# A six-stage decoder kernel: loading the causal attention's weights in the combining stage, and ranking experts with one comparison per pair

## The chip, the cores and the metric

The kernel runs on 1 core of a Trainium2 chip, as one program. The metric is the device time of one execution in microseconds (us); of several executions the median counts. TensorE (PE) multiplies matrices, VectorE (DVE), ScalarE (ACT) and GpSimd (POOL) work element by element, and SyncE (SP) issues nearly all of the transfers between the device memory and the on-chip memory.

## The reference

The program is a post-norm decoder of two layers on 8 sequences of 256 tokens with 512 features, 2048 tokens in all. Every stage adds to the residual `x` and normalises it:

```
x = layernorm(x + sparse_attention(x))
x = layernorm(x + recurrence(x, ctx))
x = layernorm(x + mixture_of_experts(x))      # 16 experts, the best 4 of each token, and a shared one
x = layernorm(x + causal_attention(x))
x = layernorm(x + cross_attention(x, ctx))
x = layernorm(x + feed_forward(x))
```

Two pieces matter here. The router of the mixture:

```
probs = softmax(x @ gate_w.T)                 # 2048 x 16
vals, idx = top_k(probs, 4)                   # of equal values the lower index goes first
w = vals / sum(vals)
```

And the projections of the causal attention, in which queries and keys are turned by a fixed rotation before they are normalised: `q = q * cos + swapped(q) * sin`. As the rotation depends on the feature alone, it can be put into the weights: `wq * cos + wq_swapped * sin`, and likewise for the keys and the biases.

## The kernel before, in words

The residual stays in on-chip memory the whole time, as 128 partitions by 4 chunks of features by 2048 tokens. The stages are blocks of code, one after the other. At the end of a block all engines meet at a barrier, so a block takes as long as its last engine. Within a block each engine has its own list of instructions, in the order of the code, and waits on semaphores; a helper `step` puts a wait behind a DVE instruction for that instruction's own end.

**The router** (`route`). PE computes the 16 logits of each token and turns them so that a token lies on a partition; 2048 tokens are then 128 partitions by 16 groups (`NTOK`). DVE makes the softmax `p` (128 x 16 x 16) and ranks the experts: L1043 compares all pairs by "greater" (128 x 4096 results), L1044 by "equal", L1045 multiplies the second with a constant table in which the other expert has the lower index, L1048 adds the two, L1049 sums over the other expert, which gives the rank. L1050 makes the mask of the best four, L1054 picks the ranks 0 to 3, and L1056 to L1060 make the shares. From L1064 on DVE works out where each token goes, from sums that PE makes of the mask; the block ends with DVE's L1102. Beside that, ACT copies the tokens' rows twice (L1004 and L1005, once for each of the 16 groups), and POOL subtracts the one from the other (L1026, 16 instructions, each of which waits for ACT's two copies of its group).

**Experts** then take 47 routed tiles and 8 shared ones through the FP4 weights and add the results to rows in device memory. **combine** loads these rows (eight transfers, L1516), turns them on PE (L1526) and adds them to the residual on DVE (L1534).

**The norm behind it** (`layer_norm` with layer 2) centres (L186), squares (L231), averages on PE and scales (L197) the residual in four tiles. While it runs, SP issues the loads of the causal attention's weights (`load_next`: the table of the rotation, then `wq`, `wqr`, `bq`, `bqr`, and so on to `bo`), and POOL folds the rotation into them (`prepare_next`, L1569 to L1574 for q and again for k, each waiting for its loads). As POOL's folding is part of the norm's block, the causal attention's block starts when both the norm and the folding are done; its PE waits for `folded` and for the last weights as well.

The order of the transfers is that of SP's list: all of them are issued on one queue. What lies behind one another there is given by the code alone.

Of the kernel before, what the change touches and what calls it, by code (L numbers as in the profile page):

```python
# [13 lines left out]
ALU = mybir.AluOpType  # L14
ACT = mybir.ActivationFunctionType
AX = mybir.AxisListType
# [34 lines left out]
           ("head8", 8), ("blk16", P), ("expert_lt", 256),  # L51
# [15 lines left out]
def constants():  # L67
# [3 lines left out]
    def put(name, value):  # L71
        a, b = COL[name]
        c[:, a:b] = value
# [11 lines left out]
    e = np.arange(E_ROUTED)  # L85
    put("expert_lt", (e[None, :] < e[:, None]).reshape(1, 256))
# [34 lines left out]
def bc(ap, axis, shape):  # L121
    return ap.unsqueeze(axis).to_broadcast(shape)
# [777 lines left out]
def route(nc, g, a):  # L900
# [3 lines left out]
    with ExitStack() as ctx:  # L904
        def sb(name, shape, dt=F32):
            return ctx.enter_context(nc.sbuf_tensor("r_" + name, shape, dt))

        def sem(name):
# [6 lines left out]
        big = [sb(f"big{i}", [P, NTOK, E, E]) for i in range(2)]  # L915
# [28 lines left out]
            sem(n) for n in ("mask_ready", "counted", "blocks_ready", "rows_ready", "tokens_ready", "rows_found"))  # L944
        x_turned, x_scaled, x_high, x_low, stored, iota_ready, shares_ready = (
# [74 lines left out]
        @block.gpsimd  # L1020
        def _(pool):
            pool.memset(shares[:, :, E:32], FP8_GAIN * X_GAIN).then_inc(shares_ready, 1)
            for n in range(NTOK):
                pool.wait_ge(x_scaled, n + 1)
                pool.wait_ge(x_high, n + 1)
                pool.tensor_tensor(rows[:, n, 1, :], scaled[:, n, :], rows[:, n, 0, :], ALU.subtract)\  # L1026
                    .then_inc(x_low, 1)

        @block.vector
        def _(dve):  # L1030
            step = Chain(dve, step_sem)
            full, small = [P, NTOK, E, E], [P, NTOK, E]
# [9 lines left out]
            other, mine = bc(p[:, :, :], 2, full), bc(p[:, :, :], 3, full)  # L1042
            dve.tensor_tensor(big[0][:, :, :, :], other, mine, ALU.is_gt)  # L1043
            step(dve.tensor_tensor(big[1][:, :, :, :], other, mine, ALU.is_equal))  # L1044
            step(dve.tensor_tensor(big[1][:, :, :, :].rearrange("p n e f -> p n (e f)"),  # L1045
                                   big[1][:, :, :, :].rearrange("p n e f -> p n (e f)"),
                                   bc(g.const("expert_lt"), 1, [P, NTOK, E * E]), ALU.mult))
            step(dve.tensor_tensor(big[0][:, :, :, :], big[0][:, :, :, :], big[1][:, :, :, :], ALU.add))  # L1048
            step(dve.tensor_reduce(rank[:, :, :], big[0][:, :, :, :], AX.X, ALU.add))  # L1049
# [449 lines left out]
def combine(nc, g):  # L1499
    NTOK, GROUP = T // P, 2  # L1500
    with ExitStack() as ctx:
# [9 lines left out]
        @block.sync  # L1511
        def _(sp):
            rows = g.sum_dram[0:T, :].rearrange("(n p) f -> p n f", p=P)
            for i, s in enumerate(landed):
                part = slice(i * GROUP, (i + 1) * GROUP)
                sp.dma_start(mixed[:, part, :], rows[:, part, :]).then_inc(s, 16)  # L1516

# [1042 lines left out]
def decoder(nc, a, out, stop=99):  # L2560
    with ExitStack() as ctx:
# [40 lines left out]
        def mixture():  # L2602
            with ExitStack() as inner:
                g.rows = inner.enter_context(nc.sbuf_tensor("moe_rows", [P, N_ROUTED * HALVES], I32))
                g.expert_of = inner.enter_context(nc.sbuf_tensor("moe_expert_of", [1, N_ROUTED], I32))
                route(nc, g, a)
                experts(nc, g, a)
                combine(nc, g)

        def causal():  # L2610
            with ExitStack() as inner:
                load, fold = causal_weights(nc, g, a, inner)
                layer_norm(nc, g, g.xt, g.xt, 2, load_next=load, prepare_next=fold)
                causal_attention(nc, g, a)
# [134 lines left out]
```

## Time and profile before

| What | Value |
|---|---|
| median of 3 runs | 2637.74 us (2634.4 to 2638.51) |
| the profiled execution's own time | 2634.15 us |
| its span | 2632.2 us |
| PE, DVE, ACT, POOL busy | 2009.7, 1850.9, 1297.3, 945.4 us |
| the router's block | from about 610 to 696 us of the span |
| combine | from about 1356 to 1372 us |
| the norm behind it | from about 1372 to 1419 us |

The span runs from the first to the last instruction; the execution's own time is 1.95 us longer. Busy time is summed over the whole program, and no engine is busy throughout: what a part of the change is worth has to be read in its own block, from the engine that ends the block.

### The profile page before, as it was taken

How to read it: one execution, taken by the hardware profiler on the slowest of the kernel's cores; microseconds unless marked ns; L12 is line 12 of the kernel's file. 1: busy time of each engine (PE TensorE's matmuls, PEld its weight loads, DVE VectorE, ACT ScalarE, POOL GpSimd, SP SyncE). 2: the span in 40 equal slices, each digit the busy share in tenths (PEclk: the TensorE clock that was granted, in tenths of full speed). 3: DMA queues.
4: the chain of work that ended last, by engine and by line, in shares of the span. 5: the costliest groups of instructions: out<-in, count | busy, mean ns of one | idle time of the engine just before them, and what ended most of it. 6: DMA issues, size and time to landing. Idle time of an engine off the chain costs nothing. (4 is left out here: it accounts for less than half of the span.)

```text
span 2632.2 us, 33369 instructions
## 1 busy us (share of the span) xinstructions
PE 2009.7 (76%) x12104; PEld 1245.7 (47%) x12139; DVE 1850.9 (70%) x2514; ACT 1297.3 (49%) x2147; POOL 945.4 (36%) x547
## 2 busy tenths in 40 slices
PE   2888765025499999999956799988994776699985
PEld 1456642012376666666633566753542332244442
DVE  4249984986777888888843465554443997999976
ACT  0013322655386776776713232325554875466656
POOL 1014443213246777877725222224101000444330
PEclk8988877557699999999988899998997898899998
DMA  3225655001538999999951000002335330000001
GB/s 145 64 102 189 219 199 221 0 0 33 194 111 265 265 276 271 259 271 277 255 144 63 1 1 1 1 27 102 96 96 181 133 111 1 0 1 1 0 1 64
DMA packets 119668, 305.52 MB, mean 116 GB/s; under 512 B 29521, under 2 KB 49489, under 8 KB 115794
## 3 DMA queue, kind: packets, MB, share of 16 engines
q1 hardware_dynamic: 98450, 252.58, 26.3%
q0 software_dynamic: 21056, 50.84, 10.1%
q8 instruction: 95, 1.56, 0.2%
q14 instruction: 67, 0.55, 0.1%
HBM read 215.67 MB, written 88.77 MB: 116 GB/s over the span
## 5 line engine op out<-in xcount | busy, mean ns | idle before, releaser
L1330 PE MATMUL x_group<-x_xt,x_gu 128*128 128x256 f16 x2640 | 362.0, 275 | 33.4 <-DVE x_part L1441 17.9
L1441 DVE SCALAR_TENSOR_TENSOR x_part<-x_group,x_scale,x_part 128x256 f32<-128x256 f32 x660 | 286.5, 474 | 94.9 <-ACT x_part L1383 84.0
L1296 POOL TENSOR_TENSOR x_part<-x_part 128x512 f32<-128x512 f32 x165 | 236.0, 1430 | 169.5 <-DVE x_part L1441 168.7
L1330 PEld LDWEIGHTS x_group<-x_xt,x_gu 128*128 128x128 fp8e4 x2640 | 229.4, 98 | 140.6 <-issue 60.0
L1383 ACT ACTIVATE x_part<-x_group,x_scale 128x256 f32<-128x256 f32 x660 | 264.5, 472 | 10.8 <-PE x_group L1330 10.6
L2440 POOL TENSOR_TENSOR f_part<-f_part 128x1024 f32<-128x1024 f32 x44 | 120.5, 2738 | 187.6 <-DVE f_part L2467 187.6
L158 PE MATMUL mean_n<-residual,const_tables 128*128 128x512 f32 x160 | 78.7, 647 | 139.8 <-PEq L765 104.1
L1776 POOL TENSOR_TENSOR c_pt<-c_pt,const_tables 128x1024 f32<-128x1024 f32 x32 | 75.8, 2369 | 255.7 <-ACT c_pt L1750 255.7
L2338 PE MATMUL f_group<-f_x_hi,f_raw 128*128 128x512 f16 x352 | 138.7, 394 | 33.0 <-DVE f_part L2467 25.7
L1287 POOL DMA_INDIRECT mixed_rows<-x_y,moe_rows x94 | 150.1, 1597 | 32.0 <-issue 20.1
L1347 PE MATMUL x_y_ps<-x_d_hi,x_h_hi 128*128 128x512 f32 x330 | 157.8, 478 | 2.7 <-ACT x_y L1405 1.8
L1396 ACT ACTIVATE x_h_hi<-x_h 128x256 fp32r<-128x256 f32 x165 | 68.8, 417 | 166.6 <-DVE x_h L1449 141.0
L2204 ACT ACTIVATE z_pt<-z_s 128x1024 f32<-128x1024 f32 x128 | 119.2, 1063 | 51.2 <-PE z_s L2175 51.0
L2467 DVE SCALAR_TENSOR_TENSOR f_part<-f_group,f_scale,f_part 128x512 f32<-128x512 f32 x176 | 124.0, 742 | 26.3 <-ACT f_part L2389 22.2
L1454 DVE TENSOR_TENSOR x_h_lo<-x_h,x_h_hi 128x256 fp32r<-128x256 f32 x165 | 138.2, 837 | 0.5 <-ACT x_h_hi L1396 0.5
L2338 PE MATMUL f_group<-f_x_lo,f_raw 128*128 128x512 f16 x352 | 138.1, 392 | 0.0
L2389 ACT ACTIVATE f_part<-f_group,f_scale 128x512 f32<-128x512 f32 x176 | 110.8, 678 | 43.6 <-PE f_group L2338 43.5
L1347 PE MATMUL x_y_ps<-x_d_lo,x_h_hi 128*128 128x512 f32 x330 | 130.8, 396 | 0.0
L1347 PE MATMUL x_y_ps<-x_d_hi,x_h_lo 128*128 128x512 f32 x330 | 129.4, 392 | 0.0
L231 ACT ACTIVATE squares_n<-centred_n 128x2048 f32<-128x2048 f32 x24 | 45.7, 1905 | 150.1 <-DVE centred_n L186 150.1
L158 PEld LDWEIGHTS mean_n<-residual,const_tables 128*128 128x128 f32 x160 | 32.8, 208 | 182.8 <-issue 182.8
L2352 PE MATMUL f_y<-f_h_hi,f_w_hi 128*128 128x512 f32 x176 | 105.1, 597 | 3.2 <-DVE f_h_lo L2479 2.2
(332 smaller groups left out, 4993.2 us busy)
## 6 DMA issues: line engine op xcount, KB each, us to landing
x_d_hi<-down_hi SPq DMA_DIRECT2D x50, 768.0 KB
x_d_lo<-down_lo SPq DMA_DIRECT2D x50, 768.0 KB
x_gu<-codes_gu SPq DMA_DIRECT2D x50, 384.0 KB
p_w<-d_s SPq DMA_DIRECT2D x17, 768.0 KB, 7.7
down_hi<-p_hi SPq DMA_DIRECT2D x17, 768.0 KB, 3.9
down_lo<-p_lo SPq DMA_DIRECT2D x17, 768.0 KB, 6.3
aux<-ct SPq DMA_DIRECT2D x2, 4096.0 KB, 15.3
cross_values<-y_v_out SPq DMA_DIRECT2D x16, 512.0 KB, 2.8
```

The source lines that it names most:

```text
L158: mm = pe.matmul(mean_ps[t % 2][:, :], g.const("mean"), tile(src, t)[:, c, :], start=c == 0, stop=c == C - 1)
L1287: pool.indirect_dma_start(out=g.sum_dram, out_offset=bass.IndirectOffsetOnAxis(ap=g.rows[:, at:at + 1], axis=0), in_=y[u][:, k, :], in_off ...
L1296: pool.tensor_tensor(x[:, 0, :, :], x[:, 0, :, :], x[:, 1, :, :], ALU.add).then_inc(summed, 1)
L1330: mm = pe.matmul(group_ps[s % 2][:, q, :], codes[:, q, col:col + P], xt[u][:, k, q, :], start=k == 0, stop=k == 1)
L1347: mm = pe.matmul(y_ps[half][:, :], x[u][:, k, rows], w[v][:, k, :], start=k == 0 and i == 0, stop=k == G_I - 1 and i == 2)
L1383: act.activation(part[n % PARTS][:, q, o % 2, :], group_ps[s % 2][:, q, :], ACT.Copy, scale=scale[v][:, o, q:q + 1]).then_inc(ev_act, 1)
L1441: dve.scalar_tensor_tensor(x, group_ps[s % 2][:, 2 + q, :], scale[v][:, o, 2 + q:3 + q], x, ALU.mult, ALU.add).then_inc(ev_dve, 1)
L1454: dve.tensor_tensor(h_lo[j % 2][:, n % G_I, :], h[n % 2][:, :], h_hi[j % 2][:, n % G_I, :].bitcast(F32), ALU.subtract).then_inc(h_ready, 1)
L2204: act.activation(pt[n % RING_P][:, :, :, :], s_ps[n % 3][:, :, :, :], ACT.Exp, scale=HDX ** -0.5)\
L2338: mm = pe.matmul(group_ps[c][:, :], codes[:, n, C * k + c, :], x[t % 2][:, c, :], start=i == 0, stop=i == 1)
L2440: pool.tensor_tensor(x[:, 0, :, :], x[:, 0, :, :], x[:, 1, :, :], ALU.add).then_inc(summed, 1)
L2467: dve.scalar_tensor_tensor(x, group_ps[c][:, :], scale[:, N % G_F, k, c:c + 1], x, ALU.mult, ALU.add)\
```

## The change

1. The eight loads of `combine` are followed on SP by the loads of the causal attention's weights. These buffers are therefore laid out before `combine`, which moves from the function `mixture` to the function `causal`. The norm gets no `load_next` any more; POOL's folding stays in it.
2. The ranks come from 30 comparisons. For expert `e` the experts before it are compared by "greater or equal" and those behind it by "greater", each with the value of `e` of the same token. The results go straight to one table, `beats`, whose diagonal is never written; POOL sets the table to zero at the start of the block, and DVE waits for that once. The comparison by "equal", the multiplication and the addition go, as does the second big table.
3. The constant table of the lower index (256 columns) goes, and with it 256 of the columns that the first transfer of the program loads.

```diff
-           ("head8", 8), ("blk16", P), ("expert_lt", 256),
+           ("head8", 8), ("blk16", P), 
...
-        big = [sb(f"big{i}", [P, NTOK, E, E]) for i in range(2)]
+        beats = sb("beats", [P, NTOK, E, E])
...
+            pool.memset(beats[:, :, :, :], 0.0).then_inc(cleared, 1)
             pool.memset(shares[:, :, E:32], FP8_GAIN * X_GAIN).then_inc(shares_ready, 1)
...
-            other, mine = bc(p[:, :, :], 2, full), bc(p[:, :, :], 3, full)
-            dve.tensor_tensor(big[0][:, :, :, :], other, mine, ALU.is_gt)
-            step(dve.tensor_tensor(big[1][:, :, :, :], other, mine, ALU.is_equal))
-            step(dve.tensor_tensor(big[1][:, :, :, :].rearrange("p n e f -> p n (e f)"),
-                                   big[1][:, :, :, :].rearrange("p n e f -> p n (e f)"),
-                                   bc(g.const("expert_lt"), 1, [P, NTOK, E * E]), ALU.mult))
-            step(dve.tensor_tensor(big[0][:, :, :, :], big[0][:, :, :, :], big[1][:, :, :, :], ALU.add))
-            step(dve.tensor_reduce(rank[:, :, :], big[0][:, :, :, :], AX.X, ALU.add))
+            dve.wait_ge(cleared, 1)
+            for e in range(E):
+                for f, op in ((slice(0, e), ALU.is_ge), (slice(e + 1, E), ALU.is_gt)):
+                    if f.stop > f.start:
+                        other = p[:, :, f]
+                        last = dve.tensor_tensor(beats[:, :, e, f], other, bc(p[:, :, e], 2, [P, NTOK, f.stop - f.start]), op)
+            step(last)
+            step(dve.tensor_reduce(rank[:, :, :], beats[:, :, :, :], AX.X, ALU.add))
...
-def combine(nc, g):
+def combine(nc, g, load_next):
...
                 sp.dma_start(mixed[:, part, :], rows[:, part, :]).then_inc(s, 16)
+            load_next(sp)
...
-                combine(nc, g)
...
                 load, fold = causal_weights(nc, g, a, inner)
-                layer_norm(nc, g, g.xt, g.xt, 2, load_next=load, prepare_next=fold)
+                combine(nc, g, load)
+                layer_norm(nc, g, g.xt, g.xt, 2, prepare_next=fold)
```

What DVE has in a row at the ranks, before (a row is line, operation, output<-inputs and the shape of the output; `r_p` is the softmax, `r_big` the two tables):

```order
L1040 TENSOR_TENSOR r_p<-r_p,r_m 128x256
L1043 TENSOR_TENSOR r_big<-r_p 128x4096
L1044 TENSOR_TENSOR r_big<-r_p 128x4096
L1045 TENSOR_TENSOR r_big<-r_big,const_tables 128x4096
L1048 TENSOR_TENSOR r_big<-r_big 128x4096
L1049 TENSOR_REDUCE r_rank<-r_big 128x256
L1050 TENSOR_SCALAR r_mask<-r_rank 128x256
```

And now, the first of the 30 comparisons (`r_beats` is the new table):

```order
L1040 TENSOR_TENSOR r_p<-r_p,r_m 128x256
L1047 TENSOR_TENSOR r_beats<-r_p 128x16x15
L1047 TENSOR_TENSOR r_beats<-r_p 128x16
L1047 TENSOR_TENSOR r_beats<-r_p 128x16x14
L1047 TENSOR_TENSOR r_beats<-r_p 128x16x2
L1047 TENSOR_TENSOR r_beats<-r_p 128x16x13
```

Four instructions with 4096 elements on a partition have become 30 with 16 to 240; the widths 1 to 15 stand there twice each, 3840 elements in all. The sum over the other expert and all that follows are as before.

What SP has in a row at the end of the mixture, before (`m_mixed` are the rows that combine adds; a branch stands at the border of a block):

```order
L1516 DMA m_mixed<-mixed_rows 128x2x512 x8
L1501 UNCONDITIONAL_BRANCH
L252 UNCONDITIONAL_BRANCH
L1551 DMA c_rope<-rope 128x1024
L1555 DMA c_wq<-wq 128x2048
L1555 DMA c_wqr<-wqr 128x2048
L1557 DMA c_bq<-bq 128x4
L1557 DMA c_bqr<-bqr 128x4
L1555 DMA c_wk<-wk 128x2048
```

And now:

```order
L1516 DMA m_mixed<-mixed_rows 128x2x512 x8
L1552 DMA c_rope<-rope 128x1024
L1556 DMA c_wq<-wq 128x2048
L1556 DMA c_wqr<-wqr 128x2048
L1558 DMA c_bq<-bq 128x4
L1558 DMA c_bqr<-bqr 128x4
L1556 DMA c_wk<-wk 128x2048
```

The thirteen loads have moved ahead of the border between combine and the norm, straight behind the eight loads of the rows, in an unchanged order among themselves.

## Rows read from the trace of the kernel before

**Rows 1.** The page's first line.
```profile
span 2632.2 us, 33369 instructions
```

**Rows 2.** Timeline of DVE in the router (start us, us, engine, line, operation, out<-in).
```profile
632.65 5.33 DVE L1043 TENSOR_TENSOR r_big<-r_p 128x4096 f32<-128x4096 f32 x1
...
653.90 4.42 DVE L1049 TENSOR_REDUCE r_rank<-r_big 128x256 f32<-128x4096 f32 x1
658.36 1.11 DVE L1050 TENSOR_SCALAR r_mask<-r_rank 128x256 f32<-128x256 f32 x1
659.50 4.60 DVE L1054 TENSOR_SCALAR r_pick<-r_rank 128x256 f32<-128x256 f32 x4
664.14 1.25 DVE L1056 TENSOR_TENSOR r_p<-r_p,r_mask 128x256 f32<-128x256 f32 x1
...
667.72 0.41 DVE L1064 COPY r_total<-r_count 128x256 f32<-128x256 f32 x1
```

**Rows 3.** Timeline of POOL in the router: the whole, then single instructions.
```profile
632.54 34.98 POOL L1026 TENSOR_TENSOR r_rows<-r_scaled,r_rows 128x512 f16<-128x512 f32 x16 [22.03 <-ACT r_rows L1005]
...
638.96 5.34 POOL L1026 TENSOR_TENSOR r_rows<-r_scaled,r_rows 128x512 f16<-128x512 f32 x1
...
655.95 1.15 POOL L1026 TENSOR_TENSOR r_rows<-r_scaled,r_rows 128x512 f16<-128x512 f32 x1
657.06 1.15 POOL L1026 TENSOR_TENSOR r_rows<-r_scaled,r_rows 128x512 f16<-128x512 f32 x1
```

**Rows 4.** Timeline of DVE in the router once POOL has ended.
```profile
669.22 0.43 DVE L1069 TENSOR_TENSOR r_running<-r_running,r_total 128x256 f32<-128x256 f32 x1
669.56 0.28 DVE L1070 TENSOR_REDUCE r_tiles<-r_over 128x16 f32<-128x128 f32 x1
...
670.10 0.17 DVE L1072 TENSOR_TENSOR r_base<-r_ends,r_tiles 128x16 f32<-128x16 f32 x1
...
671.59 1.23 DVE L1076 TENSOR_TENSOR r_picked<-r_pick,r_place 128x1024 f32<-128x1024 f32 x1
```

**Rows 5.** Timeline of the router: ACT's last second copy, PE's counts of the mask.
```profile
648.83 0.62 ACT L1005 ACTIVATE r_rows<-r_x 128x512 f16<-128x512 f32 x1
...
659.52 2.07 PE L990 MATMUL r_count<-r_mask,const_tables 128*128 128x256 f32 x4 [11.48 <-DVE r_mask L1050]
```

**Rows 6.** Timeline of POOL at the program's start.
```profile
7.60 3.51 POOL L327 MEMSET values<- 128x4096 f32 x1
```

**Rows 7.** Timeline around the end of combine: SP's issues, PE's first and last turns.
```profile
1356.58 4.20 SPq L1516 DMA_DIRECT2D m_mixed<-mixed_rows  x8
...
1360.38 5.82 PE L1526 MATMUL m_turn<-const_tables,m_mixed 128*128 128x128 f32 x32 [25.23 <-DMA m_mixed<-mixed_rows]
...
1370.47 1.09 PE L1526 MATMUL m_turn<-const_tables,m_mixed 128*128 128x128 f32 x8 [0.20 <-DMA m_mixed<-mixed_rows]
1372.72 0.35 SPq L1551 DMA_DIRECT2D c_rope<-rope  x1
```

**Rows 8.** Transfers by line in 1372.5 to 1395 us (KB each, median us to landing).
```profile
c_bqr<-bqr SPq DMA_DIRECT2D x1, 2.0 KB, 7.7
```

**Rows 9.** Timeline of the norm: POOL's first and last folding, DVE's last scaling, PE's next block.
```profile
1382.45 4.53 POOL L1569 TENSOR_TENSOR c_wq<-c_wq,c_rope 128x2048 f32<-128x2048 f32 x1 [35.55 <-DMA c_bqr<-bqr]
...
1403.10 6.32 DVE L197 TENSOR_TENSOR residual<-centred_n,rs_n 128x2048 f32<-128x2048 f32 x2 [2.46 <-ACT rs_n L243]
...
1414.16 4.49 POOL L1574 TENSOR_TENSOR c_wk<-c_wk,c_wkr 128x2048 f32<-128x2048 f32 x1
1419.23 8.62 PE L1625 MATMUL c_work<-residual,c_wq 128*128 128x256 f32 x32 [16.44 <-PEq L130]
```

**Rows 10.** The program's start: the first transfer, and DVE's first instruction.
```profile
const_tables<-consts SPq DMA_DIRECT2D x1, 1128.5 KB, 5.1
...
19.15 0.15 DVE L346 CAST fp_shifts<-const_tables 128x1 int32<-128x1 f32 x1 [19.15 <-DMA residual<-xt]
```

More of the change, by code:

```diff
@@ L84, in constants @@
     put("blk16", (p[:, None] // 16 == p[None, :] // 16) / 16.0)
-    e = np.arange(E_ROUTED)
-    put("expert_lt", (e[None, :] < e[:, None]).reshape(1, 256))
     freq = (np.float32(10000.0) ** (-(np.arange(0, D, 2, dtype=np.float32) / np.float32(D)))).astype(np.float32)
@@ L944, in route @@
             sem(n) for n in ("mask_ready", "counted", "blocks_ready", "rows_ready", "tokens_ready", "rows_found"))
+        cleared = sem("cleared")
         x_turned, x_scaled, x_high, x_low, stored, iota_ready, shares_ready = (
@@ L1031, in _ @@
             step = Chain(dve, step_sem)
-            full, small = [P, NTOK, E, E], [P, NTOK, E]
+            small = [P, NTOK, E]
             chosen = [P, NTOK, K, E]
```

## The prediction

> **What bounds the kernel now.** I read the page first, then the timeline of each of the three blocks that the change touches, engine by engine, and for the loads the table of transfers. The span is 2632.2 us [rows 1]; no single engine fills it, so the question in each block is which engine ends it.
>
> In the router DVE ends the block: its instructions follow one another without a gap from 632.65 on. The four with 4096 elements take 21.25 us together (632.65 to 653.90), the sum 4.42, and from 658.36 to 667.72, 9.36 us, pass with mask, picks and shares, although these are small: the mask alone took 1.11 us, the four picks 1.15 each, a product of 256 elements 1.25 [rows 2]. After 667.5 a product of the same 256 elements takes 0.43 us, 16 elements 0.17 and 1024 elements 1.23 [rows 4]. That is 0.155 us and a further 1/960 us for each element of a partition, and an instruction that need not wait for the one ahead starts 0.09 us before that one's record ends (669.22 to 669.56 is 0.34 for 256 elements).
>
> What differs is POOL. Its 16 subtractions run from 632.54 to 667.52. One that meets a comparison of DVE lasts 5.34 us, and one beside DVE's sum starts 1.11 us after the one before (655.95, 657.06) [rows 3]. Beside the picks the distance is that of the picks, 4.64/4 = 1.16 [rows 2]. So the two engines take turns: 4096/960 = 4.27 and some 1.03 of POOL give the 5.3 us of a comparison, and a pick gets in once for each subtraction. A small DVE instruction pays a whole turn of POOL, as long as POOL has one left, and the sum (one input) pays none.
>
> At the end of the mixture the order is: the rows' loads are issued at 1356.58, PE gets the last of them at 1370.47, the weights' loads are issued from 1372.72 on [rows 7], `bqr`, the last that POOL needs for q, is issued fifth and takes 7.7 us to landing [rows 8], and POOL, which has waited for it, starts at 1382.45. The last of POOL's folding starts at 1414.16 and takes 4.49, so POOL ends at 1418.65; DVE's last scaling ended at 1409.42; PE starts the causal attention at 1419.23 [rows 9]. POOL's folding ends this block, 9.2 us after the norm itself.
>
> **The change part by part.**
>
> *The comparisons.* Alone, they are 3840 elements in 30 instructions: 3840/960 = 4.0 us and 30 times 0.065 (0.155 less the 0.09 of overlap) = 1.95, together 5.95 us [rows 4]. They are not alone. ACT ends the last copy at 649.45 [rows 5], POOL can do a subtraction per 1.11 to 1.16 us, and 16 turns of 1.16 from 632.54 end at 651.1. In each turn one comparison of DVE fits (on average 128 elements, 0.13 us), 16 by 651.1; the other 14 then take 0.2 each, 2.8 us. The comparisons end at about 653.9, when they also end now: of the 21.25 us nothing is saved, since four long instructions with four turns are exchanged for thirty short ones with all sixteen.
>
> But then POOL is done, and what follows the sum pays no turns any more. Mask 0.43 and 0.03 of wait, four picks 4 x 0.34 + 0.13, product and sum of 256 elements 0.46 each, two instructions of 16 elements 0.2 each, shares 0.34: 3.7 us in place of 9.36 [rows 2, 4]. The router gains 5.7 us. PE's counts of the mask take 2.07 us behind it [rows 5], and DVE asks for them 3.2 us after it: they stay off the path. All behind L1064 keeps its length, as it already ran without POOL. The stores of the rows, which wait for POOL, come earlier and do not end the block.
>
> Bounds: at best the sum hides POOL's turns as now, and 10 instead of 16 fall on the comparisons, 5 us more gain (10.7). At worst each comparison takes what 256 elements take (0.43) behind all 16 turns: 12.9 + 16.5 = 29.4, 8.2 us lost for 5.7 won, a loss of 2.5. I take 5.7, since the picks show the price of a short instruction directly.
>
> The Trainium skill ("SBUF — State Buffer", Who interferes with whom) speaks against this part: a DVE instruction with two inputs from this memory and a POOL instruction that reads it exclude one another for the whole instruction, so thirty would have thirty occasions to wait. The turns above agree with it; but POOL has only sixteen subtractions to make DVE wait for. Its page "VectorE: DVE Perf Modes" (The TRN2 errata) puts the measured fixed cost at some 150 cycles per instruction where the rows give 0.065 us for unchained ones; by that figure the 14 free comparisons would cost 1.3 us more and the sum below would end 1.3 us later (an estimate).
>
> *POOL's zeroing.* 128 x 4096 takes 3.51 us [rows 6]. POOL otherwise waits 22.03 us for ACT at that place [rows 3]: it costs nothing, and without that cover it would cost DVE nothing before 632.65 either.
>
> *The loads.* SP's list has them directly behind the rows' loads, so they are issued from 1360.8 on, 4.20 us after 1356.58, 0.5 us each, and wait for nothing. Nothing else stands behind them on SP in that block; the SP queue they are moved past is only the border. If the queue serves in order, the rows come when they come now and the weights follow without a pause. PE's last chunk is there at 1370.47. The distance of its chunks (512 KB in about 1.44 us: seven between 1360.38 and 1370.47 [rows 7]) is 364 KB/us. Table, `wq` and `wqr` are 2560 KB: 7.0 us, and 0.7 for the small `bq` and `bqr`: POOL starts at about 1378.2 rather than 1382.45, 4.2 us earlier.
>
> POOL's chain took 36.2 us (1382.45 to 1418.65), of it about 7.6 of waiting for DVE's four scalings, which take the same turns with it. With the start moved, I go through it again: first scaling after `wq`'s last product (1392.2 to 1394.45, DVE half a microsecond later than now, in front of a pause of that length), second 1399.0 to 1401.2, third 1406.0 to 1408.25, fourth to 1410.65, then POOL's last 4.5 to 1415.15. The waits come to 8.3, and the block ends 3.5 us earlier, still by POOL. DVE's norm ends 1.2 us later, behind a cover of 4.5.
>
> Bounds: at best POOL starts when the block starts, and the norm (1409.42) ends it: 9.2 us. At worst the queue serves old and new loads side by side; then the rows still out at 1360.8, some 3.2 MB, take twice their time, the norm starts 7.5 us later, and POOL's 37 us from 1380 give 1417: a gain of 1.5; if all weights came ahead of the last row (16 us), 7 us of loss. I take 3.5, by the rows' even distance at landing, which one queue in order explains.
>
> *The table.* 128 of 1128.5 KB go from the first transfer, which takes 5.1 us; DVE and PE wait for it and the residual until 19.15 [rows 10]. In proportion that is 0.58 us, at least 0; I take 0.3, as part of the 5.1 is latency.
>
> *Sum.* 5.7 + 3.5 + 0.3 = 9.5 us. The profiled execution took 2634.15 us (span and 1.95 us around it), so 2624.65. The median of the three runs is 3.6 us above that execution; I carry the difference over and predict 2628 us. About 0.2% (5.3 us) is what this kernel's measurement can tell from no change; the forecast stands beyond it.
>
> **The rivals.**
>
> *The turns stay on the comparisons and the followers* (POOL is not through by the sum, because DVE's short instructions hold it up more than a pick does). For: a product of 256 elements took 1.25, a pick 1.15 [rows 2]. Against: only the widest comparisons are as long as that, and 16 x 1.25 from 632.54 still end at 652.5. Its price: up to 5 us of the router's gain. 2633.
>
> *The loads share the transfer engines.* The rows come later, the norm starts later, and the gain of that block goes. For: the loads move into the stretch in which the rows are on their way. Against: the even distance of the rows. It leaves 5.7 + 0.3 us: 2632; with all weights first, 2639.
>
> *Slower: narrow pieces.* A comparison is 16 pieces (one per token) of 1 to 15 elements. If DVE lost time at each piece's start, 30 x 16 = 480 pieces would pay. At the 0.065 us that an instruction pays, that is 31.2 us, and the kernel takes 2659. It decides from 9.5/480 = 0.02 us a piece. Against: 1024 elements in pieces of 16 (L1076) take 1.23 us, just the price without pieces [rows 4]; for: no row has pieces of 1 to 7.
>
> *The loads arrive early but POOL doesn't profit*, for instance because it is held at the block's border: only where the loads land before 1372.5, which 2.5 MB behind the rows cannot.
>
> **How the numbers follow.** Forecast 0.70 (own range 2624 to 2632); turns stay 0.13 (2633); loads share 0.12 (2632, at the extreme 2639); narrow pieces 0.05 (2659). The range of 2621 to 2634 leaves out the last, half of the sharing at its worst, and what the bounds allow beyond a gain of 16. Faster by more than 0.2% (below 2632.5): nearly all of the forecast, half of the sharing and a third of the turns, 0.80. Within 0.2%: the rest of these, 0.15. Slower: 0.05.
>
> **What would show it.** In the timeline of DVE, the first sixteen or so comparisons at a distance of about 1.16 us and the later ones at about 0.2; DVE's sum starting at about 21 us after the first comparison; mask to L1064 in 3.7 us. POOL's sixteenth subtraction ending some 18.6 us after its first. In combine, PE's last turn 13.9 us after the first issue, as now; POOL's first folding 4 us earlier against that issue, and its last product, not DVE's scaling, ending the norm's block. The prediction is wrong if the comparisons at the end stay at over 0.5 us, if the rows land later than now, or if the router's block keeps its 86 us.

## The result, and the profile after

The changed kernel takes 2624.89 us (median of 5 runs, 2623.51 to 2625.37), the kernel before 2637.74 us in the same runs (median of 5, 2632.89 to 2638.51). The ratio is 0.9952, with a 95% interval of 0.9941 to 0.9962: 0.5% faster. Predicted were 2628 us, 2621 to 2634.

The page of the changed kernel, its first lines; [rows 1] has the first of them for before:

```profile
span 2623.0 us, 33398 instructions
## 1 busy us (share of the span) xinstructions
PE 2016.4 (77%) x12104; PEld 1250.2 (48%) x12139; DVE 1845.5 (70%) x2540; ACT 1299.5 (50%) x2147; POOL 930.8 (35%) x548
```

The span is 9.2 us shorter, while DVE's busy time fell by 5.4 us and PE's grew by 6.7: what counts can't be read from busy times. It is read by cutting the span at five instructions that both kernels have:

| Stretch | before, us | after, us | difference |
|---|---|---|---|
| start to the router's first logit product | 612.0 | 612.8 | +0.8 |
| to the router's last instruction (L1102) | 83.79 | 77.55 | -6.2 |
| to combine's first load of rows | 660.8 | 661.1 | +0.4 |
| to PE's first product of the causal attention | 62.65 | 56.89 | -5.8 |
| to the end | 1213.0 | 1214.6 | +1.6 |

So the router gained 6.2 us for a predicted 5.7 and the loads' stretch 5.8 for 3.5, and some 1.6 us were given back behind the second. The first row is scatter: it lay between 610.9 and 613.5 in the executions below, whose only edit ahead of the router is the length of the first transfer.

The traces show 9.2 us of gain, the medians 12.9. The traced execution of before, 2634.15 us, was a quick one, 2.7 to 3.9 us under the medians of that kernel in all the runs below. In which stage its slower executions lose the rest, no trace shows.

**The router.** Timeline of DVE and POOL after; [rows 2, 3] are the same places before.

```profile
633.52 21.56 DVE L1047 TENSOR_TENSOR r_beats<-r_p 128x240 f32<-128x240 f32 x30
655.12 4.42 DVE L1049 TENSOR_REDUCE r_rank<-r_beats 128x256 f32<-128x4096 f32 x1
659.57 0.29 DVE L1050 TENSOR_SCALAR r_mask<-r_rank 128x256 f32<-128x256 f32 x1
659.90 0.90 DVE L1054 TENSOR_SCALAR r_pick<-r_rank 128x256 f32<-128x256 f32 x4
660.83 0.42 DVE L1056 TENSOR_TENSOR r_p<-r_p,r_mask 128x256 f32<-128x256 f32 x1
...
662.58 0.42 DVE L1064 COPY r_total<-r_count 128x256 f32<-128x256 f32 x1
...
646.78 3.55 DVE L1047 TENSOR_TENSOR r_beats<-r_p 128x112 f32<-128x112 f32 x3
...
653.51 1.57 DVE L1047 TENSOR_TENSOR r_beats<-r_p 128x192 f32<-128x192 f32 x7
...
611.00 3.51 POOL L1021 MEMSET r_beats<- 128x4096 f32 x1 [55.45 <-POOLq L128]
633.41 19.07 POOL L1026 TENSOR_TENSOR r_rows<-r_scaled,r_rows 128x512 f16<-128x512 f32 x16 [18.65 <-ACT r_rows L1004]
```

The comparisons take 21.6 us, as long as the four wide instructions before (21.25). While POOL still has subtractions, three of them take 3.55 us; after POOL's end at 652.48, seven take 1.57. POOL's sixteen are through in 19.1 us (before: 35.0). The four picks now take 0.90 us where they took 4.60, and from the mask to L1064 3.0 us pass in place of 9.4.

**Combine.** Timeline of SP and PE after; [rows 7] before.

```profile
1351.48 4.01 SPq L1516 DMA_DIRECT2D m_mixed<-mixed_rows  x8
1355.53 0.51 SPq L1552 DMA_DIRECT2D c_rope<-rope  x1
...
1361.42 2.78 SPq L1559 DMA_DIRECT2D c_wv<-wv  x1
1364.25 2.16 SPq L1560 DMA_DIRECT2D c_bv<-bv  x1
1366.45 1.29 SPq L1561 DMA_DIRECT2D c_wo<-wo  x1
1367.78 0.43 SPq L1562 DMA_DIRECT2D c_bo<-bo  x1
...
1364.64 1.09 PE L1527 MATMUL m_turn<-const_tables,m_mixed 128*128 128x128 f32 x8 [0.26 <-DMA m_mixed<-mixed_rows]
1368.66 8.74 PE L156 MATMUL mean_n<-residual,const_tables 128*128 128x512 f32 x16 [2.92 <-PEq L1501]
```

PE starts to turn the last rows (`m_turn`) 13.2 us after the first issue (before 13.9): the rows are not held up by the loads behind them. But SP's issues, 0.5 us each at first, grow to 2.8 and 2.2 us, and SP is through only at 1368.2, 2.5 us after PE's last product of `m_turn` and 1.6 after DVE's last addition. The block ends with SP; PE idles 2.92 us in place of 1.21, and the norm's first products take 8.74 us, where the same sixteen took 7.11 before.

**The norm.** Timeline of POOL, DVE and PE after; [rows 9] before.

```profile
1371.26 4.51 POOL L1570 TENSOR_TENSOR c_wq<-c_wq,c_rope 128x2048 f32<-128x2048 f32 x1 [29.63 <-DMA c_bqr<-bqr]
...
1385.50 4.54 POOL L1570 TENSOR_TENSOR c_wk<-c_wk,c_rope 128x2048 f32<-128x2048 f32 x1 [0.17 <-POOL c_wq L1575]
1390.00 2.25 POOL L1571 TENSOR_TENSOR c_bk<-c_bk,const_tables 128x4 f32<-128x4 f32 x1
...
1399.05 4.50 POOL L1575 TENSOR_TENSOR c_wk<-c_wk,c_wkr 128x2048 f32<-128x2048 f32 x1
...
1387.67 4.53 DVE L195 TENSOR_TENSOR residual<-centred_n,rs_n 128x2048 f32<-128x2048 f32 x1
...
1400.63 7.27 DVE L195 TENSOR_TENSOR residual<-centred_n,rs_n 128x2048 f32<-128x2048 f32 x2 [1.60 <-ACT rs_n L241]
...
1408.37 9.39 PE L1626 MATMUL c_work<-residual,c_wq 128*128 128x256 f32 x32 [8.05 <-PEq L128]
```

POOL starts 19.8 us after combine's first issue (before 25.9), 6.1 us earlier. Its last product ends at 1403.55, but the block doesn't end with it: DVE's last two scalings run to 1407.90. Their row shows the turns: the first of the two is ready at 1400.63, waits for POOL's last product (1399.05 to 1403.55), and only then come two times 2.2 us. At 1387.67 it is the same: 4.53 us for work of 2.3, because POOL's product of 1385.50 runs to 1390.04, and then POOL's product of four elements takes 2.25 us, because DVE has the turn.

The clock in these places, changed kernel, two stretches of PE (us, PE busy, granted clock, share and GB/s of the transfers):

```profile
1368.40:1372.40 4.00, 3.74 (x5) 0.57 1.03 417
...
1408.40:1412.40 4.00, 4.00 (x10) 0.50 0.00 0
```

1.00 is 2.4 GHz, 0.50 is 1.2 GHz. Both stretches follow a pause of PE (2.92 and 8.05 us). Before, the first of them ran at 1.00 behind a pause of 1.21 us, the second at 0.62 in its first 4 us, behind a pause of 16.44. So the length of the pause alone does not give the price.

**The start.** Transfer and first DVE instruction after; [rows 10] before.

```profile
const_tables<-consts SPq DMA_DIRECT2D x1, 1000.5 KB, 4.6
...
18.15 0.15 DVE L344 CAST fp_shifts<-const_tables 128x1 int32<-128x1 f32 x1 [18.15 <-DMA residual<-xt]
```

DVE starts 1.0 us earlier. ACT's last copy of the first products begins at 35.26, before at 35.30: by then nothing of it is left, as the first products took 16.41 us in place of 15.45.

### The profile page after: what moved, and what is told of

Same layout as the page of the kernel before. It is cut to its first block and busy times, and to the rows that moved or that the text cites. A ratio compares the mean times of both kernels' runs of the same rounds, so it can differ in the third digit from the quotient of the medians.

```text
span 2623.0 us, 33398 instructions
## 1 busy us (share of the span) xinstructions
PE 2016.4 (77%) x12104; PEld 1250.2 (48%) x12139; DVE 1845.5 (70%) x2540; ACT 1299.5 (50%) x2147; POOL 930.8 (35%) x548
## 5 line engine op out<-in xcount | busy, mean ns | idle before, releaser
L1287 POOL DMA_INDIRECT mixed_rows<-x_y,moe_rows x94 | 150.1, 1597 | 31.9 <-issue 19.8
```

What stands on the lines that cost most here:

```text
L1287: pool.indirect_dma_start(out=g.sum_dram, out_offset=bass.IndirectOffsetOnAxis(ap=g.rows[:, at:at + 1], axis=0), in_=y[u][:, k, :], in_off ...
```

## The experiments

Each is timed against the kernel before on the same chip; its medians there were 2636.9 to 2638.0 us. The theory: two instructions of DVE and POOL that both read on-chip memory take turns, one for one; this sets the router's time, and now the end of the norm too. The rival in the router: the narrow comparisons are slow in themselves. For the rest: what the late issues of SP and the lower clock of PE take back.

**The parts alone.** e1 has the ranks and the shorter table, and the loads in the norm; e2 has the loads alone.

```diff
 # e1: as changed, but
-def combine(nc, g, load_next):
+def combine(nc, g):
...
-            load_next(sp)
...
-                layer_norm(nc, g, g.xt, g.xt, 2, prepare_next=fold)
+                layer_norm(nc, g, g.xt, g.xt, 2, load_next=load, prepare_next=fold)
...
 # e2: the kernel before, with the opposite
```

> The new ranks and the shorter table alone; the loads stay in the norm. If the router's gain is worth in the end what its block shows (633.52 to 662.58 against 632.65 to 667.72, 6.0 us less), and nothing downstream takes it back, the time is 6.0 us under the kernel before, some 2631 us, and the changed kernel's remaining gain (2624.9) is the loads'. Rival: the short comparisons cost what they save and the gain of the changed kernel is the loads' alone: no difference from before. In the trace the stretch from DVE's first comparison to L1064 is to be 29.1 us as in the changed kernel, whatever the loads do.

> The loads alone; ranks as before. From combine's first issue to the causal attention's first product of PE the changed kernel took 56.89 us and the kernel before 62.65: 5.8 us less, so some 2632 us if the blocks are independent. If the two parts add up, this gain and that of the ranks alone make the 12 us of the changed kernel within the intervals; the profile's own difference of spans (9.2 us) would say that 2 to 3 us of the 12 are the scatter of the kernel before. Rival: the blocks are not independent (the clock that PE is granted depends on what lies ahead), and one of the two alone brings more than its share.

e1: 2626.41 us (2625.46 to 2628.37), ratio 0.9964 (0.995 to 0.9978). e2: 2630.57 us (2629.22 to 2632.14, 11 runs), ratio 0.998 (0.9971 to 0.9989). By the medians, -10.4 and -6.3 would be 16.7 together, and the change gave 12.9 in its own runs. e1 is 4.6 us under the 2631 that were expected of it. The traces say where: its router is 6.6 us shorter (6.2 in the changed kernel), its stages ahead 1.1 us, which is scatter, and its end of the mixture 0.8. The rest of some 2 us is that the profiled execution of before, 2634.15, was a quick one among those of 2632.9 to 2640.8. In e2 the stretch from combine's first issue to causal attention is 4.4 us shorter, and 0.4 are given back. So the ranks are worth 6.2 to 6.6 us and the loads about 4, by the trace; by the times alone their sizes are known to some 3 us only, as the intervals of the ratios say. e2 has the mark of SP's issues too, without the ranks:

```profile
1373.87 10.18 PE L158 MATMUL mean_n<-residual,const_tables 128*128 128x512 f32 x16 [2.90 <-PEq L1501]
```

**e7: POOL held until the comparisons are done.** It tells the theory from the rival of narrow pieces directly.

```diff
             pool.memset(shares[:, :, E:32], FP8_GAIN * X_GAIN).then_inc(shares_ready, 1)
+            pool.wait_ge(step_sem, 5)
             for n in range(NTOK):
                 pool.wait_ge(x_scaled, n + 1)
```

> The changed kernel, and GpSimd's 16 subtractions of the token rows wait until the router's 30 comparisons are done. Theory of turns: a comparison has its distance of 1.15 us only because a subtraction of GpSimd stands between it and the next. So the 30 comparisons end 6 us after the first (21.6 in the changed kernel); GpSimd does 4 subtractions beside the sum over the comparisons, which takes no turns, and the other 12 stand between the small instructions behind it, at about 1 us each: from the first comparison to the end of the small instructions ahead of the block one-hot 31 us, where the changed kernel needs 36.4: about 2620 us. Rival: the comparisons are bound by something of their own, such as their narrow pieces; they still need about 20 us, and the subtractions come on top, 2630 us or more.

Timeline of DVE and POOL in e7:

```profile
633.61 6.17 DVE L1048 TENSOR_TENSOR r_beats<-r_p 128x240 f32<-128x240 f32 x30
...
644.60 4.63 DVE L1055 TENSOR_SCALAR r_pick<-r_rank 128x256 f32<-128x256 f32 x4
...
639.87 19.12 POOL L1027 TENSOR_TENSOR r_rows<-r_scaled,r_rows 128x512 f16<-128x512 f32 x16 [25.04 <-DVE r_beats L1048]
```

Thirty comparisons take 6.17 us without POOL beside them; 15.4 of the 21.6 are turns. The rival falls. The turns are now paid by the picks (4.63 for 0.90) and their neighbours, but the sum over the comparisons (4.42 us) takes none, and about four of POOL's subtractions pass beside it. From the first comparison to the block one-hot 30.1 us pass (36.35 in the changed kernel). The kernel takes 2617.68 us (2616.68 to 2619.45), ratio 0.9924 (0.9908 to 0.9939): one wait on POOL is worth 7 us, 6.5 of them in the router's stretch (71.0 for 77.55).

**e4: the turns taken out of the way.** 14 of the 16 groups of rows are transposed on PE between the logit products, and ACT's copies of them move along, so POOL has all but two subtractions behind it when DVE compares.

```diff
...
+            turn(0)
+            turn(1)
...
             for t in range(NT):
                 for c in range(C):
...
+                    if t < NT - 1:
+                        turn(2 + C * t + c)
...
```

> The changed kernel with 14 of the 16 tokens' turns on PE (and ACT's copies and so POOL's subtractions) taken between the products of the logits rather than behind them. Theory of the turns: POOL then has done all but two or three of its subtractions when DVE begins to compare; the comparisons take 6 us and at most 3 turns of 1.03, 6 to 9 us in place of 21.6, while the logits come some 6.5 us later, since PE does 14 turns of about 0.5 us between them. The router's block ends 5 to 9 us earlier than in the changed kernel: 2616 to 2620 us. Rival: the first comparisons are slow by themselves (their order, their narrow pieces) or by ACT's work, not by POOL's: then they still take about 20 us and the later logits make the kernel 6 us slower than the changed one, 2631 us.

```profile
640.16 8.02 DVE L1062 TENSOR_TENSOR r_beats<-r_p 128x240 f32<-128x240 f32 x30
...
640.04 2.43 POOL L1041 TENSOR_TENSOR r_rows<-r_scaled,r_rows 128x512 f16<-128x512 f32 x2 [5.44 <-ACT r_rows L1012]
```

5.95 us for the thirty and two turns of 1.0: 8.0. The logits take 23.5 us from first to last product in place of 15.7, the comparisons 13.5 less, and the router is 5.4 us shorter (72.1 for 77.55 us): 2617.37 us (2615.96 to 2620.34), ratio 0.9929 (0.9916 to 0.9943).

**e3: the loads split.** Those that POOL doesn't need for q and k go back into the norm, so that SP doesn't end combine.

```diff
+    def load_late(sp):
         sp.dma_start(g.w1["wv"][:, :, :], a["wv1"]).then_inc(g.loaded1["v"], 16)
...
-                layer_norm(nc, g, g.xt, g.xt, 2, prepare_next=fold)
+                layer_norm(nc, g, g.xt, g.xt, 2, load_next=load_late, prepare_next=fold)
```

> The changed kernel with only the table of the rotation and the loads for q and k behind the rows' loads; the four for v and o go back to the norm. Theory: combine ended with SP, whose issues of wv, bv and wo took 2.78, 2.16 and 1.29 us instead of some 0.5, and PE, idle for 2.92 us, came back at half the clock, so that the first centring came 1.6 us later than before. Then SP ends its issues near 10 us after the first one, combine ends with DVE's last addition (about 15.3 us after the first issue, where it was 17.2), the granted clock stays at 1.00 into the norm, POOL starts as in the changed kernel, and the norm ends 2 to 3 us earlier: some 2622 us. Rival: combine was held up by the transfers themselves, which the weights' share slows; then the rows and the norm come as in the changed kernel, and only the last issue moves: 2625 us.

Timeline of PE, DVE and POOL in e3:

```profile
1365.31 7.11 PE L156 MATMUL mean_n<-residual,const_tables 128*128 128x512 f32 x16 [1.33 <-PEq L1501]
...
1399.68 6.09 DVE L195 TENSOR_TENSOR residual<-centred_n,rs_n 128x2048 f32<-128x2048 f32 x1 [0.57 <-ACT rs_n L241]
...
1399.13 4.50 POOL L1576 TENSOR_TENSOR c_wk<-c_wk,c_wkr 128x2048 f32<-128x2048 f32 x1
```

The first step holds: SP is through at 1359.6, PE idles 1.33 us, and the norm's first products take 7.11 us. Yet the kernel takes 2624.58 us (2623.3 to 2625.21), ratio 0.9954 (0.9941 to 0.9968), the same as the changed one. The row of DVE shows where the gain went: the last scaling is ready at 1399.68, half a microsecond after POOL has begun its last product, waits to 1403.63 and ends at 1405.77. From the first issue to causal attention 56.57 us pass, against 56.89, and behind it 0.9 us more is given back than in the changed kernel (1215.5 to the end; the first projection takes 9.83 us). The rival's time of 2625 us was met, but not by its cause: combine was held up by SP's issues, as its end shows.

**e5 and e6: both moves, and the scalings without turns.** e5 is e3 and e4 together. In e6, also, ScalarE leaves `rs` in PSUM, so that a scaling reads only one operand from on-chip memory that POOL reads too.

```diff
+        if layer == 2:
+            rs = [ctx.enter_context(nc.psum_tensor(f"rs{i}_n2", [P, TT], F32)) for i in range(2)]
...
```

> The changed kernel with both moves together: the loads of wv, bv, wo and bo stay in the norm (as in e3), and 14 of the 16 token turns stand between the logit products (as in e4). Theory: the two act on different stages and add. e4 ran in 2617.4 us, and e3 was 0.3 us under the changed kernel, so about 2617 us; the norm's mean starts within 1.5 us of PE's last turn. Rival: a clock that is granted over more than one stage makes them overlap, and the sum is 1 to 2 us off, 2616 to 2619 us.

> As e5, and in the norm ahead of causal attention ScalarE writes rs, the factor of the scaling, to PSUM in place of SBUF, so that VectorE's four scalings have one operand there, as its centrings have. Theory: in the changed kernel VectorE's scalings take turns with GpSimd's folding (4.5 us each for a scaling where its work is 2.2 us, and 2.1 to 6.4 us for GpSimd's products where they need 0.2 to 4.5), and the centrings with their PSUM operand take none (2.29 us while GpSimd works). So the scalings come to about 2.3 us each, GpSimd's folding runs without a gap in about 28.6 us, and the last scaling ends right behind rs and no longer behind GpSimd's last product: the norm ends 3 to 4 us earlier, of which the slower clock at causal attention's start takes back at most 1: 2613 to 2615 us where e5 gives 2617. Rival: the scalings wait for GpSimd with a PSUM operand too, and the time is that of e5 within 0.5 us.

e5: 2617.91 us (2616.57 to 2620.74), ratio 0.9926 (0.9913 to 0.994): as e4, since e3 added nothing. e6: 2618.85 us (2615.6 to 2621.73), ratio 0.9928 (0.9915 to 0.9942): no gain in time, a miss. Its timeline (DVE, POOL, PE):

```profile
1381.34 2.28 DVE L198 TENSOR_TENSOR residual<-centred_n,rs_n 128x2048 f32<-128x2048 f32 x1
...
1398.18 2.29 DVE L198 TENSOR_TENSOR residual<-centred_n,rs_n 128x2048 f32<-128x2048 f32 x1 [1.67 <-ACT rs_n L244]
...
1380.19 4.54 POOL L1589 TENSOR_TENSOR c_wk<-c_wk,c_rope 128x2048 f32<-128x2048 f32 x1 [0.18 <-POOL c_wq L1594]
1384.69 0.21 POOL L1590 TENSOR_TENSOR c_bk<-c_bk,const_tables 128x4 f32<-128x4 f32 x1
...
1362.28 8.80 PE L159 MATMUL mean_n<-residual,const_tables 128*128 128x512 f32 x16 [1.85 <-PEq L1519]
```

The mechanism is shown: a scaling takes 2.28 us in the middle of POOL's products, these have no gaps, and from the first centring to causal attention 33.3 us pass where e5 needed 37.2. What hid it in the traced execution, against e5's: the stages ahead of the router took 2.3 us more and the experts 1.4, which no edit explains; PE was at the lower clock longer in combine, so DVE's last addition ended 0.5 us later behind PE's last product there, and the norm's first products again took 8.80 us behind a pause of 1.85. The first projection is slow in both, 9.97 us here and 9.82 in e5.

**e9 to e12: PE kept at work through the pause.** Behind the norm's last variance PE multiplies something that nobody reads: 16 such products on the changed kernel (e9), 14 on e6 (e10), and, with the size put right, 8 (e11) and 7 (e12).

```diff
+            if layer == 2:
+                for i in range(16):
+                    pe.matmul(mean_ps[0][:, :], g.const("mean"), centred[3][:, i % C, :], start=True, stop=True)
```

> The changed kernel, and behind the norm's last variance TensorE does 16 products that nobody reads (128x512, about 0.45 us each, 7.2 us), in the 8 us in which it waits for the norm's end. Theory: TensorE comes to causal attention's first projection at the lower clock because it idles ahead of it (granted 0.50 in its first 4 us), so 32 products take 9.4 us where they need some 6.9 at the full clock; with the fillers the first projection runs at the full clock, and causal attention gives back nothing: 2.5 us less, about 2622.4 us. Rival: the clock there has another cause, or another engine ends that part, and the time stays at 2624.9 us.

> e5 (both moves), with rs on PSUM as in e6 and 14 such fillers behind the norm's last variance. Theory: e6's norm was 3.9 us shorter than e5's from its first centring to causal attention's first product (33.3 for 37.2 us), which its time of the whole did not show because the stages ahead of the router came 2.4 us later in it and the norm's first products ran at the lower clock; the fillers are worth about 2.5 us more at the first projection. So 2617.9 - 3.9 - 2.5 = 2611.5 us, 2610 to 2614. Rival: what the norm gains is taken back behind it whatever is done, 2617 to 2619 us.

> As e9 with 8 fillers in place of 16: each was two instructions on TensorE and took 0.87 us, so that the 16 needed 13.9 us and ended 4 us behind the norm. Eight need 7.0 us and end ahead of it. Theory: the first projection's products keep the 7.1 us that they took in e9 (9.4 in the changed kernel), and nothing is late: 2624.9 - 2.3 = 2622.6 us. Rival: the time comes back later, 2624.5 us or more.

> As e10 with 7 fillers in place of 14: they end ahead of the norm, so causal attention's first product comes some 5 us earlier than in e10, at about 1400.5 us for 1405.4 if the stages ahead take as long. Theory: 2617.4 - 5 = 2612.4 us. Rival: 2616 us or more, where the 6 us of additional TensorE work in e10 had served something else than the first projection.

e9: 2627.88 us (2626.88 to 2628.76), ratio 0.9963 (0.9949 to 0.9976), 3 us slower than the changed kernel. Timeline of PE in e9:

```profile
1398.15 13.90 PE L181 MATMUL mean_n<-centred_n,const_tables 128*128 128x512 f32 x32
1412.49 7.14 PE L1629 MATMUL c_work<-residual,c_wq 128*128 128x256 f32 x32 [0.45 <-PEq L128]
```

Each of the sixteen is two instructions on PE, 0.87 us in all, so that they end at 1412.05, 6.2 us behind DVE's last scaling (1405.81). But the projection takes 7.14 us in place of 9.39, as expected. e10: 2617.38 us (2614.9 to 2621.9), ratio 0.9924 (0.9911 to 0.9938), with the same fault: its fillers end 5.5 us behind the last scaling. e11: 2621.07 us (2620.38 to 2624.87), ratio 0.9939 (0.9925 to 0.9953); the projection takes 7.15 us and the stretch to the end 1213.2 us, where the changed kernel has 1214.6. Its interval overlaps that of the changed kernel, and the traced execution, 2624.87 us, was the slowest of its five. So the fillers' effect on the projection is shown, and of the time 1.4 us in the trace; the 3.8 us between the medians are not. That trace also shows what the length of a pause does not tell: here the norm's first products ran at a granted clock of 1.00 behind as long a pause as in the changed kernel. Timeline of PE in e11:

```profile
1369.83 7.11 PE L156 MATMUL mean_n<-residual,const_tables 128*128 128x512 f32 x16 [2.94 <-PEq L1504]
```

e12: 2611.25 us (2610.49 to 2612.87), ratio 0.9901 (0.9886 to 0.9916). Timeline of PE in e12, and the clock of the first projection:

```profile
1389.69 6.17 PE L184 MATMUL mean_n<-centred_n,const_tables 128*128 128x512 f32 x14
1396.81 7.14 PE L1648 MATMUL c_work<-residual,c_wq 128*128 128x256 f32 x32 [0.94 <-PEq L128]
...
1396.80:1400.80 4.00, 4.00 (x19) 1.00 0.00 0
```

From combine's first issue to causal attention 52.7 us pass, from there to the end 1212.7. e12 is 13.6 us faster than the changed kernel and 26.5 faster than the one before.

**e8: the table at its old length**, its 256 columns read by nobody.

```diff
-            ("head8", 8), ("blk16", P), 
+            ("head8", 8), ("blk16", P), ("expert_lt", 256),
```

> The changed kernel with the 256 columns of the comparison table loaded again, read by nobody. Theory: VectorE starts 1 us later, as in the kernel before (19.1 us for 18.1), but TensorE's first products run at half clock up to about 23 us either way, so that the end of the first stage's products stays where it is: no difference, within 0.3 us of the changed kernel's 2624.9. Rival: the table's shorter load is worth its whole 1.0 us, 2625.9.

```profile
const_tables<-consts SPq DMA_DIRECT2D x1, 1128.5 KB, 5.0
...
18.74 0.15 DVE L344 CAST fp_shifts<-const_tables 128x1 int32<-128x1 f32 x1 [18.74 <-DMA residual<-xt]
```

2626.06 us (2624.37 to 2628.38), ratio 0.9956 (0.9941 to 0.9972). The number is nearer to the rival's 2625.9, but the trace doesn't bear either out: DVE starts at 18.74, and in kernels with the short table it started between 18.15 (changed) and 18.9 (e11). ACT's last copy began at 35.90 in e8, and between 34.5 and 36.2 in the kernels with the short table. What the table is worth, at most 1 us, lies below the scatter of the start and stays open.

## Why the prediction came out as it did

*The comparisons and their followers (5.7 predicted, 6.0 measured to L1064, 6.2 for the block).* The mechanism and its sizes held: 16 turns of 1.16 and then short ones; 21 us predicted and 21.6 measured for the thirty; 3.7 (its terms make 3.6) and 3.0 for the followers, as the mask and the picks took 0.29 and 0.23 us each where it put in 0.43 and 0.34; POOL through in 18.6 and 19.1. e7 and e4 show that turns make these times and not the pieces: 6.17 and 8.02 us for the same thirty instructions. The prediction had 5.95 for them alone.

The rule that the prediction took from the Trainium skill ("SBUF — State Buffer", Who interferes with whom) has a second half: a DVE instruction with at most one input from this memory, outside the modes that use two ports, doesn't contend. e6's scalings agree with it, 2.28 us beside POOL's products in place of 4.5. The number of inputs alone is not enough: the sum (one input) takes no turns, as the prediction has it, but the mask and the picks have one input too and took them before (1.11 and 1.15 us), and the picks again in e7. The fixed cost of some 150 cycles that the Trainium skill ("VectorE: DVE Perf Modes", The TRN2 errata) gives for a single instruction would make the thirty 8.7 us long, by an estimate from that page and 3840 elements; e7's 6.17 decide: (6.17 - 4.0)/30 is 0.07 us for each, when none waits for the one ahead.

*POOL's earlier start (4.2 predicted, 6.1 measured).* Mis-sized. The prediction took the rows' pace, 364 KB/us, for the weights (by its own rows 3584 KB in 10.09 us, 355 KB/us). They came faster: from PE's start on the last rows to POOL's first product 6.6 us passed, not 7.7, and the rows themselves came 0.7 us earlier against the first issue. That the queue serves in order was right: no row came later.

*The norm's end (POOL by prediction).* Missed: DVE's last scaling ended the block. The prediction walked POOL's chain with 8.3 us of waiting for DVE, and left DVE a cover of 4.5. POOL took 32.3 us for work of 28.3 (e6), so it waited only 4, and the waits fell on DVE, whose last scaling ended 4.35 us behind POOL's last product. Starting POOL earlier moved its products to other places between the scalings, and with them who waits for whom. e3 shows that this now decides the block: the norm started earlier, and its end moved by 0.3 us.

*Combine's end (as now by prediction).* Missed. "0.5 us each" held for most of the first issues; behind the 8.5 MB of rows and first weights, `wv`, `bv` and `wo` took 1.3 to 2.8 us each and SP ended the block (e2 and the changed kernel; gone in e3). Against the first issue the norm began 1.0 us later than before and 1.5 later than in e3, and its first products ran 1.6 us longer. That last cost is not fixed: behind the same pause of 2.9 us they took 7.11 us in e11 and 10.10 in e4.

*What follows causal attention's start (no change by prediction).* Missed: some 1.6 us were given back. The first projection ran longer at the lower clock, 9.39 us for 8.62, which is half of it; the queries' next two projections, 9.16 for 8.77 and 9.28 for 9.09, make most of the rest. With PE kept at work ahead of it the first projection takes 7.15 (e9, e11, e12). Why it took less before, behind the longer pause, is not shown. The net gain of the loads was about 4.1 us for a predicted 3.5: too small a gain at POOL's start and costs behind it that the prediction left out nearly met. That is luck, as the path was another.

*The table (0.3 predicted).* The transfer is 0.5 us shorter and DVE started 1.0 us earlier, without effect on ACT's last copy at 35.3: PE's first products came some 0.85 us apart up to 22.5 us of the span before and up to 23.2 after, and 0.43 apart behind that, so the earlier start brought more slow ones. Across all traced executions ACT's last copy began between 34.5 and 36.2, whatever the table's length. What the table is worth stays open.

*The carried difference (3.6 us).* The profiled execution of the changed kernel took 2625.28 us, for a predicted 2624.65. The prediction then added the 3.6 us by which the median of three runs of before lay above its profiled one. That was before's own scatter (2632.9 to 2640.8 in all its runs), and not an offset that goes with tracing: the changed kernel's profiled execution lies 0.4 us above its median. This step makes most of the 3.1 us by which the 2628 are too high.

*The rivals.* Loads sharing the transfer engines: no, rows came no later. Narrow pieces: no (e7). The turns staying on the followers: no, POOL was through 2.6 us before the sum. POOL not profiting: no, it started 6.1 us earlier against the first issue.

## What to carry to other kernels

Where DVE and POOL both read on-chip memory, count instructions rather than elements, and let POOL run beside what takes no turns (a sum, an operand in PSUM) or hold it back with one wait: here that wait brought the router as much again (6.5 us) as the new comparisons (6.2). A load that is moved earlier moves its issues too, and a worker that starts earlier meets other work, so walk the block again to see who ends it. Where PE waits for a block to end, its first products behind the pause can be dear, though not in every execution; idle products that fit into the pause gave this back at the first projection, and those that overrun it cost more.

## What the runs showed of the hardware

- SP's issue of one transfer took 0.35 to 0.8 us in the norm before, and up to 2.78 us (3.15 in e4) for `wv`, `bv` and `wo` when 8.5 MB had been issued in the 10 us ahead of them. Issued in e3's norm, some 6 us later against combine's first issue, the same three took 0.33 to 0.43 us.
- PE's sixteen products of the norm's mean took 7.1 us at a granted clock of 1.00 behind pauses of 1.21 to 1.33 us (before, e1, e3, e5, e12), and 8.80 behind 1.84 and 1.85 (e10, e6). Behind pauses of 2.90 to 2.94 us they took 8.7 to 8.8 in four traced executions (changed kernel, e7, e8, e9), 10.1 and 10.2 in two (e4, e2; the granted clock was 0.50 in their first 4 us), and 7.11 at 1.00 in one (e11). What decides between these is not shown.
- One fp32 product of 128x512 stands in the trace as two instructions and takes 0.87 us at the full clock.
- The weights came at 407 to 437 GB/s behind the rows, the rows at 387 to 405, in stretches of 4 us.
